# Cast and low part of attention's exponentials in two pieces per head

**Profile.** How to read it: one execution, slowest core, us unless ns; L and a number is a source line. 1 busy time by engine, 2 the same in 40 slices (tenths; PEclk the granted TensorE clock), 3 DMA queues, 4 the chain that set the end, 5 groups by cost and what they waited for, 6 DMA issues and landing times. The chain is left out here.

```text
span 3189.7 us, 47310 instructions
## 1 busy us (share of the span) xinstructions
PE 2344.1 (73%) x16197; PEld 1217.4 (38%) x16197; DVE 1630.1 (51%) x2880; ACT 708.7 (22%) x1161; POOL 675.6 (21%) x343
## 2 busy tenths in 40 slices
PE   0688887118860797378888539369999999999995
PEld 0255555004540343234444327234444444444442
DVE  3355565457756776646656532535434354444423
ACT  2032233202322454302112222111111111111110
POOL 1033345104650000014444322011001010010102
PEclk9899997558985899699999669689999999999997
DMA  4121120343204000211111040210010100100001
GB/s 161 50 58 44 51 58 11 132 119 73 48 1 158 1 0 1 93 40 52 37 41 48 1 158 2 79 40 2 37 40 0 39 13 27 39 0 0 0 0 53
DMA packets 106239, 144.04 MB, mean 45 GB/s; under 512 B 28672, under 2 KB 75904, under 8 KB 103040
## 3 DMA queue, kind: packets, MB, share of 16 engines
q1 hardware_dynamic: 100736, 125.52, 12.7%
q0 software_dynamic: 5376, 16.80, 1.4%
HBM read 108.38 MB, written 33.57 MB: 45 GB/s over the span
## 5 line engine op out<-in xcount | busy, mean ns | idle before, releaser
L674 PE MATMUL bank<-xt_hi,w 128*128 x2048 | 632.4, 386 | 95.1 <-POOL w L1744 95.1
L639 POOL TENSOR_TENSOR p_lo<-p_exp,p_hi 128x1280 f16<-128x1280 f32 (+2 forms) x160 | 432.9, 2706 | 722.7 <-DVE p_hi L559 722.7
L674 PE MATMUL bank<-xt_lo,w 128*128 x1024 | 395.1, 386 | 0.0
L1671 DVE SCALAR_TENSOR_TENSOR inner<-bank,gelu 128x512 f32<-128x512 f32 x128 | 88.5, 692 | 595.4 <-PE bank L674 595.4
L522 ACT ACTIVATE p_exp<-bank 128x512 f32<-128x512 f32 (+4 forms) x512 | 240.8, 516 | 543.8 <-PE bank L425 395.6
L1608 PE MATMUL bank<-w,inner_part 128*128 128x512 f16 x1536 | 342.0, 379 | 0.0
L674 PEld LDWEIGHTS bank<-xt_hi,w 128*128 128x128 f16 x2048 | 203.3, 99 | 348.0 <-issue 114.0
L1744 POOL TENSOR_TENSOR w<-code,s_lo 128x768 f16 x64 | 114.5, 1811 | 900.2 <-DVE w L1715 900.2
L578 DVE TENSOR_REDUCE top<-bank 128x1 f32<-128x512 f32 (+9 forms) x512 | 265.4, 545 | 60.9 <-PE bank L459 46.5
L1638 ACT ACTIVATE gelu<-bank 128x512 f32<-128x512 f32 x128 | 76.5, 597 | 691.9 <-PE bank L674 691.8
L1608 PEld LDWEIGHTS bank<-w,inner_part 128*128 128x128 f16 x1536 | 150.3, 98 | 181.2
(11 more groups left out here) (211 smaller groups left out, 4032.0 us busy)
## 6 DMA issues: line engine op xcount, KB each, us to landing
qk_parts_hi<-qk_part SPq DMA_DIRECT2D x32, 256.0 KB, 2.3
qk_parts_lo<-qk_part SPq DMA_DIRECT2D x32, 256.0 KB, 2.5
q_stack<-qk_parts_hi SPq DMA_DIRECT2D x64, 128.0 KB, 2.3
raw<-in_ctx_t SPq DMA_DIRECT2D x8, 1024.0 KB, 6.0
x<-in_x SPq DMA_DIRECT2D x1, 4096.0 KB, 15.0
raw<-in_x_t SPq DMA_DIRECT2D x4, 1024.0 KB, 5.9
k_stack<-qk_parts_hi SPq DMA_DIRECT2D x32, 128.0 KB, 3.0
q_stack<-qk_parts_lo SPq DMA_DIRECT2D x32, 128.0 KB, 2.5
```

The source lines that it names most:

```text
L639: nc.gpsimd.tensor_tensor(p_lo[j][0:kmax, :], p_exp[j][0:kmax, :], p_hi[j][0:kmax, :], ALU.subtract).then_inc(lo_done, 1)
L674: last = nc.tensor.matmul(out, lhs(a, c), rhs(b, c), start=(c == 0 and n == 0), stop=(c == chunks - 1 and n == 2 and not more))
L1671: nc.vector.scalar_tensor_tensor(inner[n % 2][:], core.psum[2 * (n % 2) + 1][:], H_SCALE / W_SCALE, gelu[n % 2][:], ALU.mult, ALU.mult).th ...
```

**Starting point.**

- median of 3 runs: 3190.66 us
- profiled execution, own time: 3191.85 us
- its span: 3189.7 us
- TensorE busy over the span: 2344.1 us (73%)
- VectorE busy: 1630.1 us (51%)
- GpSimd busy: 675.6 us (21%)
- mean granted TensorE clock: 0.877

**Computes.**

```python
# layer 0, self-attention: 16 heads of 32, causal
att = jnp.einsum('bhid,bhjd->bhij', q, k) / HEAD_DIM ** 0.5
att = jax.nn.softmax(jnp.where(causal, att, -jnp.inf), axis=-1)
out = jnp.einsum('bhij,bhjd->bhid', att, v)
...
# layer 0, cross-attention: 8 heads, dq = 32, on x and ctx_2048
# (the call passes (4, 512, 512), so a head has 64 features)
sm = jax.nn.softmax(jnp.einsum('bhdq,bhdl->bhql', qh, kh) * scale, axis=-1)
ret = jnp.einsum('bhql,bhdl->bhdq', sm, vh)
...
# layer 1, rope attention: 16 heads of 32; only the first 10% and the last 25% of the keys count
scores = jnp.where(cam[None, None, None, :], scores, neg)
attn = jax.nn.softmax(scores, axis=-1)
out = jnp.einsum('bhqk,bhkd->bhqd', attn, v)
```

**Change tried.** The exponentials of a head are split by key tiles into a first and a second half: in the causal stage 896 and 384 columns, in the cross stage 1024 and 1024, in the rope stage 512 and 512. VectorE casts the first piece once the exponentials of its tiles are there, ahead of the maxima of the last groups, and the second after these maxima. GpSimd subtracts each piece as soon as it has been cast. The value products wait for both pieces, as do the exponentials that write the buffer anew.

```diff
+    def p_columns(half):
+        return slice(0, cfg.offset[tile_halves[1][0]]) if half == 0 else slice(cfg.offset[tile_halves[1][0]], cfg.width)
...
             def values(u, h, j):
                 n = HU * u + h
-                pe.wait_ge(lo_done, n + 1 + CREDIT)
+                pe.wait_ge(lo_done, 2 * (n + 1 + CREDIT))
...
             def exps(c, h, j, tiles):
                 n = HU * c + h
-                act.wait_ge(lo_done, n + 1)
+                act.wait_ge(lo_done, 2 * (n + 1))
...
-            def split_hi(n, j):
-                dve.wait_ge(exp_done, KT * (n + 1) + CREDIT_S)
+            def split_hi(n, j, half):
+                at = p_columns(half)
+                dve.wait_ge(exp_done, KT * n + tile_halves[half][-1] + 1 + CREDIT_S)
                 dve.wait_ge(pv_done, n + 1)
-                nc.vector.tensor_copy(p_hi[j][0:kmax, :], p_exp[j][0:kmax, :]).then_inc(hi_done, 1)
+                nc.vector.tensor_copy(p_hi[j][0:kmax, at], p_exp[j][0:kmax, at]).then_inc(hi_done, 1)
...
                 if preparing(step):
                     prepare["vector"](dve, step, i, j, HU * step + h, part_bank)
+                if on(c):
+                    split_hi(HU * c + h, j, 0)
                 if on(m):
                     maxima(m, h, ring_use(m, h, half), group_halves[1])
                 if on(c):
-                    split_hi(HU * c + h, j)
+                    split_hi(HU * c + h, j, 1)
...
-            pool.sem_inc(lo_done, CREDIT)
+            pool.sem_inc(lo_done, 2 * CREDIT)
...
                 if on(step - 2):
-                    pool.wait_ge(hi_done, HU * (step - 2) + h + 1)
-                    nc.gpsimd.tensor_tensor(p_lo[j][0:kmax, :], p_exp[j][0:kmax, :], p_hi[j][0:kmax, :],
-                                            ALU.subtract).then_inc(lo_done, 1)
+                    for half in range(2):
+                        at = p_columns(half)
+                        pool.wait_ge(hi_done, 2 * (HU * (step - 2) + h) + half + 1)
+                        nc.gpsimd.tensor_tensor(p_lo[j][0:kmax, at], p_exp[j][0:kmax, at], p_hi[j][0:kmax, at],
+                                                ALU.subtract).then_inc(lo_done, 1)
```

**Estimate beforehand.** TensorE was taken to set the pace, its waits for the low part of the exponentials (86.5 us) bounding the gain. Causal 22, cross 12 and rope 7 us sum to 41 us, giving 3150 us, range 3118 to 3184.

**Effect.** Run time stayed within half a per cent, up by 0.38%.

The changed kernel takes 3202.43 us, the median of 8 runs (3193.28 to 3214.03), against 3190.24 us of the kernel before (8 runs, 3183.86 to 3195.96). The ratio is 1.0038, 95% interval 1.0021 to 1.0056: slower by about 0.4%, where 3150 us was forecast. The profiled execution took 3193.28 us, with a granted clock of 0.877, and is the shortest of the eight; the longest, 3214.03 us, had 0.871. So the two traces, 1.4 us apart, show where the forecast gain of 41 us went, and not the whole of the 12 us.

The account below looks back on a forecast made before the run.

Parts of the forecast that it names:

- the forecast gain of 41 us: Whole kernel: 12 us from the cross stage, 22 from the causal and 7 from the rope stage, giving 3150 us.
- When TensorE is idle in these stages, it mostly waits for the low part.: Three attention stages: TensorE, when not busy, mostly stands before the value products, waiting 34.3, 28.0 and 24.2 us.
- The waits for the low part, 86.5 us, are the most that can be won, and 41 us of them would be.: Three attention stages: waits before the value products total 86.5 us, the most this path can give back; 41 us counted.
- 22 had been counted: Causal stage: the tail shortens by some 0.85 us against waits of 1.0, winning 22 of 34.3 us.
- 12 had been: Cross stage: the low part ends near 813.5 instead of 814.4, 0.9 us earlier, winning 12 of 28.0 us.
- The first piece goes ahead of the last maxima, and no other path pays.: Each head: early first piece shortens the tail; a second subtraction costs GpSimd 27 us over 160 heads, off TensorE's path.
- A cast that starts under a subtraction waits until it has ended.: Cross stage: a cast begun 0.40 us before a subtraction's end took 1.48 us, not 1.22, read as waiting for GpSimd.
- The rope stage gains 7 us.: Rope stage: first cast stands behind the preparation and its half is short, so only 7 of 24.2 us are won.
- The strongest way to the other side: All 160 heads: casts wait for GpSimd, VectorE slips 0.3 us each, adding about 25 us beyond the gain: 3215 us.
- A chance of 0.10: Whole kernel: the probability given to the change being slower by over 0.3%.

**Why the prediction was wrong.**

The main cause: the change makes VectorE late with the row maxima, which TensorE needs for its next score products and for the transposes behind them. It puts the first cast straight ahead of the last maxima, and the second cast, behind them, stands on VectorE until GpSimd's first subtraction has ended. TensorE's waits for the low part of the exponentials fell from 86.4 to 39.7 us, but its waits for VectorE's maxima rose from 60.0 to 105.6 us. With the first cast moved ahead of the preparation, where VectorE is idle, the same two pieces took 0.983 of the time before (3143.26 against 3197.68 us), and the waits for maxima were 69.9 us. With both casts put behind the maxima again it took 0.997, and these waits were 60.5 us. With the second cast given to ScalarE and the first left where the change put it, they were still 90.5 us: the larger part of the new waits goes with the place of the first cast. By time the two costs aren't told apart, since that kernel too was faster than before (0.9875) and both moves of the first cast also shortened the second one's wait.

- *When TensorE is idle in these stages, it mostly waits for the low part.* This premise left out the 60.0 us for which it stood for the maxima before the change, in the rope stage 33.4 us against 24.2 for the low part. VectorE already set the pace there in part, and the change gave VectorE more to do ahead of the maxima.
- *The waits for the low part, 86.5 us, are the most that can be won, and 41 us of them would be.* This half was right: 46.7 us of them went, 28 in the causal stage where 22 had been counted, 16 in the cross stage where 12 had been, 2.7 in the rope stage where 7 had been.
- *The first piece goes ahead of the last maxima, and no other path pays.* This is the step that failed. The sum had the earlier start of the cast and no price for the maxima behind it. In the causal stage the cast of 896 columns takes 0.62 us, the maxima come about that much later, and TensorE stood 0.66 and 0.30 us for them in one head, where before the change it stood 0.30 us once; the stage's waits for maxima rose from 23.9 to 58.7 us and its idle time from 178.8 to 188.1, where a fall by 22 had been forecast.
- *A cast that starts under a subtraction waits until it has ended.* Read rightly from one cast of 1.48 us for 1.22, but used only to shorten the gain of the cross stage. VectorE makes its calls in order, so whatever stands behind such a cast waits too. The casts' busy time went from 150.2 to 292.9 us. With the second cast given to ScalarE the time was 0.9875 of before. The cross stage was then 11.1 us shorter than with the change and the rope stage 23.2; the causal stage stayed as long (571.5 for 571.1 us), with 8.1 us less idle time and 8.5 us more busy time at a lower clock. How much of that gain is the wait, and how much VectorE's smaller load, stays open.
- *The rope stage gains 7 us.* It lost 19.6 us in the trace. With two pieces in this stage alone the kernel took 1.0070 of the time before, with two pieces everywhere else 0.9947. The waits for the low part hardly fell (24.2 to 21.5 us); that the first cast stands behind the preparation there, as was predicted, may be the reason. The loss is 6.3 us of idle time and 13.2 us of matmuls at a lower granted clock, 0.82 in place of 0.85, which the sum had no term for. Neither cost alone accounts for it. Letting the subtraction wait for both casts brought the casts from 820 to 540 ns and the stage's waits for maxima to 34.2 us (33.4 before), but the clock stayed at 0.82 and the kernel at 1.0043. With the second cast on ScalarE, and the first still ahead of the last maxima, the stage took 549.0 us, less than the 552.6 before. What lowers the clock in this stage stays open.
- *The strongest way to the other side: casts wait for GpSimd, maxima slip, TensorE waits for them, 25 us lost and 3215 us.* This had the right wait of TensorE, but put the slip to GpSimd alone and not to the place of the first cast; the new waits were 45.6 us, and that the time of 3202 us lay near its 3215 is in part luck. A chance of 0.10 was too little for it: by the order of the calls in the diff, the first cast stands ahead of the last maxima in each of the 160 heads.
- The two traces differ by 1.4 us and the medians by 12.2. The rest goes with the clock: the profiled execution had 0.877 and the slowest 0.871. What sets the clock of one execution stays open.

**What to carry to other kernels.**

A piece of work that is started earlier on an engine that works in order delays all that stands behind it there: look which of that other engine reads next, and put the piece where its engine has idle time. Here the split cost 0.4% with its first cast ahead of the maxima, and gave 1.7% with that cast ahead of a wait of its own engine. When two engines are to overlap, compare the durations of one shape alone and under the other's work before counting the overlap; a cast that ends a fixed time after the other engine's instruction isn't overlapping at all.

**What the runs showed of the hardware.**

In these traces a float32 to f16 cast on VectorE between SBUF tensors didn't run beside a subtraction on GpSimd that reads SBUF: begun under one, it ended 0.21 to 0.23 us (384 columns) or 0.54 to 0.66 us (1024 columns) after it, and one of 1024 columns took 1.64 us where it takes 0.68 alone. Maxima that VectorE takes from PSUM were not held up (1.28 us for two, 1.29 before). Two casts in a row in the causal stage were not parted by the subtraction that the first releases: so placed, those of 384 columns took 354 ns in the mean, and 1097 ns with the maxima in between.

TensorE's granted clock moved the causal and the rope stage at least as much as its waits. At one place of the rope stage before, TensorE idled for 1.66 us and, a little later, 0.25 us, and then ran at half clock, the lower of its two levels (1.2 and 2.4 GHz); after the change it idled for 1.81 and 0.72 us at the same point, behind the transpose of the maxima of half a unit, and ran at half clock longer. Cut into slices of 1 us, the whole stage has 175 with a clock below 0.8 before and 214 after. The two places (columns as above), before and changed:

```profile
1458.00:1461.00 3.00, 1.12 (x23) 0.61 (x19) 2.83 (x7) 0.45 (x1) 0.30 (x1) 1.00 0.02 5
1461.00:1465.00 4.00, 3.75 (x12) 1.45 (x12) 1.07 (x4) 0.59 (x1) 2.93 (x2) 0.57 0.04 12
```

```profile
1442.00:1446.00 4.00, 1.97 (x31) 1.07 (x28) 3.78 (x7) 0.59 (x1) 1.69 (x2) 0.99 0.03 6
1446.00:1452.00 6.00, 5.28 (x15) 2.02 (x15) 1.52 (x6) 0.59 (x1) 2.26 (x2) 0.50 0.26 89
```

In the causal stage it went the other way: 9.3 us more idle time, but a granted clock of 0.95 for 0.91, and so 14 us less busy time. The waits for the low part and the maxima there were 89 of 0.65 us in the mean before, and 106 of 0.61 us after. What kept the clock up there and not in the rope stage wasn't tried.
